# Expert tail of a transformer block: rings for routed rows and results, SyncE stores, GpSimd weight splits, five shared tiles moved

**Profiler page.** How to read it: one execution, slowest core, us unless ns; L and a number is a source line. 1 busy time by engine, 2 the same in 40 slices (tenths; PEclk the granted TensorE clock), 3 DMA queues, 4 the chain that set the end, 5 groups by cost and what they waited for, 6 DMA issues and landing times.

```text
span 1444.7 us, 19427 instructions
## 1 busy us (share of the span) xinstructions
PE 1297.4 (90%) x6024; PEld 930.4 (64%) x6024; DVE 1122.9 (78%) x2236; ACT 892.5 (62%) x1450; POOL 232.6 (16%) x221
## 2 busy tenths in 40 slices
PE   4777676899999999999999999999987999999995
PEld 2334544576666666676775676676654897888784
DVE  4956876698888887788897888888974867546678
ACT  2355565577677766667787666666665856555551
POOL 0443430000000000000000000000045001623346
PEclk9989787899999999999999999999998999999998
DMA  5000017100000000000000000100011323645635
GB/s 197 1 1 41 19 58 241 51 1 1 1 1 1 1 1 1 1 1 1 1 1 1 1 1 2 44 1 1 23 48 70 110 88 117 198 148 165 186 120 156
DMA packets 56419, 75.84 MB, mean 52 GB/s; under 512 B 8383, under 2 KB 48063, under 8 KB 56064
## 3 DMA queue, kind: packets, MB, share of 16 engines
q1 hardware_dynamic: 36030, 46.29, 9.8%
q0 software_dynamic: 6144, 16.79, 3.7%
q10 hardware_dynamic: 14146, 11.52, 2.4%
HBM read 37.27 MB, written 37.22 MB: 52 GB/s over the span
## 4 chain that ended last, share of the span: by engine, by line
PE 61%; DVE 9%; POOL 4%; issue 3%; ACT 2%; SPq 2%; DMA 2%; POOLq 0%; ACTq 0%; DVEq 0%
PE PS L1776 8%; PE PS L1705 7%; PE PS L1708 7%; PE PS L1723 6%; PE PS L1725 6%; PE PS L1724 6%; PE PS L1673 6%; PE PS L1802 4%; DVE PL L1172 3%; DVE mx L1142 3%; PE PS L1686 3%; SPq L611 2%; POOL xbuf L1497 2%; POOL y L1509 2%; PE PS L1659 2%
## 5 line engine op out<-in xcount | busy, mean ns | idle before, releaser
L755 ACT ACTIVATE PT<-PS 128x1024 f32<-128x1024 f32 x256 | 262.5, 1025 | 237.8 <-PE PS L1708 217.7
L1142 DVE TENSOR_REDUCE mx<-PS 128x1 f32<-128x512 f32 x512 | 341.2, 683 | 81.5 <-PE PS L1673 80.8
L1172 DVE TENSOR_TENSOR PL<-PT,PH 128x1024 fp32r<-128x1024 f32 x256 | 312.1, 1219 | 13.6 <-ACT PH L760 10.9
L760 ACT ACTIVATE PH<-PT 128x1024 fp32r<-128x1024 f32 x256 | 271.6, 1061 | 8.1
L1723 PE MATMUL PS<-PH,VH 128*65 128x512 f32 x512 | 230.2, 450 | 11.5 <-ACT O L770 6.9
L1725 PE MATMUL PS<-PL,VH 128*65 128x512 f32 x512 | 202.9, 396 | 0.0
L1724 PE MATMUL PS<-PH,VL 128*65 128x512 f32 x512 | 202.6, 396 | 0.0
L1673 PE MATMUL PS<-KA,Q 128*128 128x512 f32 x384 | 157.8, 420 | 8.5 <-DVE mx L1142 4.3
L1705 PE MATMUL PS<-Q,KA 128*128 128x512 f32 x384 | 127.3, 413 | 14.2 <-DMA Q<-mT 12.3
L1497 POOL DMA_INDIRECT xbuf<-nxT,slot x64 | 65.0, 1016 | 372.4 <-DVE nxT L1330 354.7
L1708 PE MATMUL PS<-Q,KB 65*128 65x512 f32 x384 | 122.4, 400 | 0.0
(11 more groups left out here) (238 smaller groups left out, 2435.4 us busy)
## 6 DMA issues: line engine op xcount, KB each, us to landing
xbuf<-xT SPq DMA_DIRECT2D x26, 384.0 KB, 4.4
xg<-xbuf SPq DMA_DIRECT2D x78, 128.0 KB
ybuf<-yo ACTq DMA_DIRECT2D x78, 128.0 KB
nxT<-in_wexp SPq DMA_DIRECT2D x9, 768.0 KB, 4.2
x<-in_x SPq DMA_DIRECT2D x8, 512.0 KB, 12.1
x_scratch<-x SPq DMA_DIRECT2D x2, 2048.0 KB, 7.4
nxT<-x_scratch SPq DMA_DIRECT2D x32, 128.0 KB, 3.3
out<-X SPq DMA_DIRECT2D x32, 128.0 KB, 2.2
```

What stands on the lines that cost most here:

```text
L755: act.activation(PT[:, gs % 2, :], PS[:, bk:bk + 2, :].rearrange("p a n -> p (a n)"), ACT.Exp, scale=0.125).then_inc(sem("pt"), 1)
L760: act.activation(PH[:, gs % 4, :], PT[:, gs % 2, :], ACT.Copy).then_inc(sem("pt_h"), 1)
L1142: dve.tensor_reduce(mx[:, qb % 2, i, c:c + 1], PS[:, k, :], AX, ALU.max).then_inc(sem("dve_out"), 1)
L1172: dve.tensor_tensor(PL[:, gs % 3, :], PT[:, gs % 2, :], phf[:, gs % 4, :], ALU.subtract).then_inc(sem("pl"), 1)
```

**Timings so far.**

| | before |
|---|---|
| median of 3 runs | 1445.41 us |
| profiled execution, its own time | 1446.51 us |
| its span | 1444.7 us |
| PE, DVE, ACT, POOL busy | 90%, 78%, 62%, 16% |
| granted TensorE clock, mean | 0.96 |
| chain that ended last: PE, DVE, POOL, DMA | 61%, 9%, 4%, 2% |

**Task.**

```python
# x: (2, 2048, 256); d = f = 256; 8 experts, top 2
def _swiglu(x, w1, w2, w3):
    return silu(x @ w1.T) * (x @ w3.T) @ w2.T
...                                   # first block; norm, attention, X = X + out
nx = _rmsnorm(X, g2)
xf = nx.reshape(-1, d)
logits = xf @ Wr.T + expert_bias
rw = softmax(logits, axis=-1)
topw, topi = top_k(rw, 2)
topw = softmax(topw, axis=-1)
combine = sum(one_hot(topi, 8) * topw[..., None], axis=1)
shared = _swiglu(xf, sW1, sW2, sW3)
h = silu(einsum('td,efd->etf', xf, eW1)) * einsum('td,efd->etf', xf, eW3)
eo = einsum('etf,edf->etd', h, eW2)
X = X + shared + einsum('te,etd->td', combine, eo)
x = x + gb * X
```

**Modification.** Routed rows get a ring of their own of eight slots (`xr`), in memory that the attention no longer needs; results get a ring of seven (`yr`) in place of three. SyncE issues the stores of results, which ScalarE issued before, and fetches routed rows nine tiles ahead of its place in the list. GpSimd splits the down half of every expert's weights (`split_down`), which VectorE did. Five shared tiles of batch 1 are placed between the routed tiles of batch 0 and of batch 1. Eight of the sixteen `norm` jobs of batch 1 move into the last attention pass, the first stretch of the tail takes 4 jobs a tile in place of 9, the router's chain gets two empty steps, and the starts and rates of the other side jobs are shifted.

```diff
+NXR = 8
+NYO = 7
+EARLY = 5
 def route_jobs(b, n):
-    return pairs([("choose", b)] * 20, n) + pairs([("count", b)] + [("place", b)] * 24, n)
+    choose = [("choose", b)] * 22
+    return (pairs(choose[:3], 3) + pairs(choose[3:16], n) + pairs(choose[16:19], 3) + pairs(choose[19:], 3)
+            + pairs([("count", b)] + [("place", b)] * 24, n))
...
         if bh == 7:
+            todo += spread(norm_jobs(1)[:4], 60, 72) + spread(norm_jobs(1)[4:8], 82, 92)
...
-TILES = ([(None, i) for i in range(NT)] + [(0, i) for i in range(NTI)] + [(1, i) for i in range(NTI)]
-         + [(None, NT + i) for i in range(NT)])
+TILES = ([(None, i) for i in range(NT)] + [(0, i) for i in range(NTI)] + [(None, NT + i) for i in range(EARLY)]
+         + [(1, i) for i in range(NTI)] + [(None, NT + i) for i in range(EARLY, NT)])
...
-    last = [x for j, p in enumerate(proj_jobs(7, 3)) for x in (norm[j], p)] + norm[4:]
-    side = [(-2, 9, last),
-            (2, 2, [j for ex in range(NE) for j in split_jobs(ex)]),
-            (2, 2.5, rlog_jobs(1)),
-            (22, 1, route_jobs(1, 5) + scatter_jobs(1)),
-            (NT + NTI + 3, 0.5, combine_jobs(0)),
-            (NT + 2 * NTI + 1, 1, combine_jobs(1))]
+    last = [x for j, p in enumerate(proj_jobs(7, 3)) for x in (norm[8 + j], p)] + norm[12:]
+    side = [(-2, 4, last),
+            (2, 2.2, [j for ex in range(NE) for j in split_jobs(ex)]),
+            (3, 2.5, rlog_jobs(1)),
+            (24, 1, route_jobs(1, 5) + scatter_jobs(1)),
+            (NT + NTI + 3, 0.45, combine_jobs(0)),
+            (NT + 2 * NTI + EARLY + 1, 1, combine_jobs(1))]
...
# SyncE
         def fetch(s):
...
-            q = s % NXG
-            experts_free(w)
-            if s >= NXG:
-                w.wait_ge(sem("tx"), s - NXG + 1)
+            keys_free(w)
+            if nth[s] % NXR >= 4:
+                w.wait_ge(sem("w_up"), 2 * (NE + 1))
+                w.wait_ge(sem("w_down"), NE + 1)
+            x_free(w, s)
...
-            sp.dma_start(xg[:, q, :], xbuf[g][i * P:i * P + P, :]).then_inc(sem(f"d_xg{q}"), 16)
+            sp.dma_start(x_slot(s), xbuf[g][i * P:i * P + P, :]).then_inc(sem(f"d_xr{nth[s] % NXR}"), 16)
+
+        def store(s):
+            g, i = TILES[s]
+            if g is None:
+                return
+            r = nth[s] % NYO
+            w.wait_ge(sem("yo"), nth[s] + 1)
+            sp.dma_start(ybuf[g][i * P:i * P + P, :], yr[r]).then_inc(sem(f"d_y{r}"), 16)
...
         for s in range(-2, NTL + 2):
-            if 2 <= s + 4 < NTL:
-                fetch(s + 4)
+            if 0 <= s - 2 < NTL:
+                store(s - 2)
+            if s == NT - 6:
+                for t in range(4):
+                    fetch(NT + t)
+            if s == NT - 2:
+                for t in range(4):
+                    fetch(NT + 4 + t)
+            if NT - 2 < s and s + 9 < NTL:
+                fetch(s + 9)
...
# ScalarE
         def down(s):
...
-            act.activation(yo[:, r, :], PS[:, 5 + s % 2, 0:256], ACT.Copy).then_inc(sem("yo"), 1)
-            w.wait_ge(sem("yo"), k + 1)
-            act.dma_start(ybuf[g][i * P:i * P + P, :], yo[:, r, :]).then_inc(sem(f"d_y{r}"), 16)
+            act.activation(yr[r], PS[:, 5 + s % 2, 0:256], ACT.Copy).then_inc(sem("yo"), 1)
...
# VectorE: split_down is taken out; GpSimd:
+        def split_down(ex):
+            k = order.index(ex)
+            hi, lo = (wsh, wsl) if ex == NE else (wh[:, ex, :, :], wl[:, ex, :, :])
+            w.wait_ge(sem("w_hi"), 3 * k + 3)
+            after_last("w_down")
+            pool.tensor_tensor(lo[:, :, 512:768], wst[:, k % 2, :, 512:768], hi[:, :, 512:768].bitcast(F32),
+                               ALU.subtract).then_inc(sem("w_down"), 1)
```

More of the change, by code:

```diff
@@ L403, in _build @@
     wst = nxT[:, :, :].rearrange("p c n -> p (c n)")[:, 0:4 * 768].rearrange("p (s c n) -> p s c n", s=2, c=2)
+    rest = nxT[:, :, :].rearrange("p c n -> p (c n)")[:, 0:12 * D].rearrange("p (s d) -> p s d", d=D)
+    late = W[0][:, 1, :, 2 * 768:2 * 768 + 2 * D].rearrange("p c (s d) -> p c s d", d=D)
+    xr = [late[:, 0, 0, :], late[:, 0, 1, :], late[:, 1, 0, :], late[:, 1, 1, :]] + [rest[:, i, :] for i in range(4)]
+    yr = [yo[:, i, :] for i in range(3)] + [rest[:, 4 + i, :] for i in range(4)]
     wsh = KA0[:, 0:2 * 768].rearrange("p (c n) -> p c n", c=2)
@@ L504, in stored, with x_slot, x_free @@
     def stored(b, r):
-        return sum(k % 3 == r for k in range(NTI * (b + 1)))
-    def fetched(s):
-        return sum(t <= s and t % NXG == s % NXG for t in routed)
+        return sum(k % NYO == r for k in range(NTI * (b + 1)))
+    def x_slot(s):
+        return xg[:, nth[s] % NXG, :] if TILES[s][0] is None else xr[nth[s] % NXR]
+    def x_free(w, s):
+        ring, n = (shared, NXG) if TILES[s][0] is None else (routed, NXR)
+        if nth[s] >= n:
+            w.wait_ge(sem("tx"), ring[nth[s] - n] + 1)
     def added_by_pool(n):
@@ L553, in load_w @@
             if k >= 2:
-                w.wait_ge(sem("w_lo"), 3 * (k - 1))
+                w.wait_ge(sem("w_up"), 2 * (k - 1))
+                w.wait_ge(sem("w_down"), k - 1)
             sp.dma_start(wst[:, k % 2, :, :], I["wexp"].rearrange("e (c p) n -> e p c n", p=P)[ex]).then_inc(
@@ L797, in chooser @@
         def chooser(b):
-            for step in range(20):
+            for step in range(22):
                 if step == 2:
@@ L801, in chooser @@
                     act.activation(r_q[:, :, :], r_l[:, :, :], ACT.Exp).then_inc(sem("r_exp"), 1)
-                if step == 17:
+                if step == 18:
                     w.wait_ge(sem("r_gap"), b + 1)
@@ L831, in fetch @@
             w.wait_ge(sem("rs"), i // NT + 1)
-            if s >= NXG:
-                w.wait_ge(sem("tx"), s - NXG + 1)
-            act.activation(xg[:, s % NXG, :], X2[:, i, :], ACT.Copy, scale=rs2[:, i:i + 1]).then_inc(sem("xg"), 1)
+            x_free(w, s)
+            act.activation(x_slot(s), X2[:, i, :], ACT.Copy, scale=rs2[:, i:i + 1]).then_inc(sem("xg"), 1)
         def split_x(s):
@@ L860, in down @@
                 return
-            k, r = nth[s], nth[s] % 3
+            k, r = nth[s], nth[s] % NYO
             w.wait_ge(sem("down"), s + 1)
-            if k >= 3:
-                w.wait_ge(sem(f"d_y{r}"), 16 * (k // 3))
-            act.activation(yo[:, r, :], PS[:, 5 + s % 2, 0:256], ACT.Copy).then_inc(sem("yo"), 1)
-            w.wait_ge(sem("yo"), k + 1)
-            act.dma_start(ybuf[g][i * P:i * P + P, :], yo[:, r, :]).then_inc(sem(f"d_y{r}"), 16)
+            if k >= NYO:
+                w.wait_ge(sem(f"d_y{r}"), 16 * (k // NYO))
+            if r >= 3:
+                w.wait_ge(sem("w_up"), 2 * (NE + 1))
+                w.wait_ge(sem("w_down"), NE + 1)
+            act.activation(yr[r], PS[:, 5 + s % 2, 0:256], ACT.Copy).then_inc(sem("yo"), 1)
         act.dma_start(tri[:, :, :], I["tri"]).then_inc(sem("d_tri"), 16)
@@ L1203, in chooser @@
             yield
+            yield
             w.wait_ge(sem("r_exp"), b + 1)
@@ L1337, in split_up @@
             dve.scalar_tensor_tensor(lo[:, dc, 0:512], wst[:, k % 2, dc, 0:512], g2c[:, dc:dc + 1],
[L1338 to L1345, removed]
+                                     hi[:, dc, 0:512].bitcast(F32), ALU.mult, ALU.subtract).then_inc(sem("w_up"), 1)
         def split_x(s):
@@ L1405, in _ @@
                 "rl_scale": rl_scale, "rl_mm": rl_mm, "choose": choose, "count": count, "place": place,
-                "scatter": scatter, "split_up": split_up, "split_down": split_down, "finish": finish}
+                "scatter": scatter, "split_up": split_up, "finish": finish}
         run(work, FRONT)
@@ L1503, in gather @@
             experts_free(w)
-            for r in range(3):
+            for r in range(NYO):
                 w.wait_ge(sem(f"d_y{r}"), 16 * stored(b, r))
@@ L1527, in _ @@
         work = {"add_bias": add_bias, "dots": dots, "shift2": shift2, "minus_one": minus_one, "k_mm": k_mm,
-                "q_hi": q_hi, "scatter": scatter, "gather": gather, "finish": finish}
+                "q_hi": q_hi, "scatter": scatter, "split_down": split_down, "gather": gather, "finish": finish}
         run(work, FRONT)
@@ L1751, in split_x @@
         def split_x(s):
-            g, q = TILES[s][0], s % NXG
-            if g is None:
+            if TILES[s][0] is None:
                 w.wait_ge(sem("xg"), nth[s] + 1)
             else:
-                w.wait_ge(sem(f"d_xg{q}"), 16 * fetched(s))
+                w.wait_ge(sem(f"d_xr{nth[s] % NXR}"), 16 * (nth[s] // NXR + 1))
             if s:
@@ L1759, in split_x @@
             for dc in range(2):
-                mm = pe.transpose(PS[:, 0, dc * P:dc * P + P], xg[:, q, dc * P:dc * P + P], ident[:, :])
+                mm = pe.transpose(PS[:, 0, dc * P:dc * P + P], x_slot(s)[:, dc * P:dc * P + P], ident[:, :])
             mm.then_inc(sem("tx"), 1)
@@ L1770, in up @@
             w.wait_ge(sem("xl"), s + 1)
```

(3 more changed lines are left out.)

**Predicted.** The prediction took the tail, its 110 tiles paced by TensorE, to bound the end, which hangs on the last routed tile. Its sum was 1445.4 - 15 - 3 + 12.7 - 2 = 1438 us, range 1429 to 1449 us.

**Effect.** Run time went up by 0.77%.

| | before | after |
|---|---|---|
| median | 1445.62 us (10 runs) | 1457.43 us (10 runs) |
| ratio to before, 95% interval | | 1.0077 (1.0063 to 1.0091) |
| profiled execution, its own time | 1446.51 us | 1458.38 us |
| its span | 1444.7 us | 1456.3 us |

What follows compares the result with a forecast made beforehand.

Steps and rivals of the forecast that it cites:

- The cost of the five tiles: Tail: five shared tiles ahead of batch 1's routed ones move the last routed tile back 12.7 us, counting fully.
- about 15 us: Tail up to the last routed tile: gain expected from about 17 us of slow first tiles, router's chain and fetch waits.
- 3 us for an earlier first tile: Start of the tail: its first tile was expected earlier, a gain of 3 us.
- TensorE's own work for the router: Tail, router of batch 1: some 14 us of the about 31 us lost, estimated to stay.
- The fetch waits: Tail: transposes waiting for fetched row tiles; fetching eight tiles ahead removes them, about 8 us if only they go.
- the other side: Whole kernel: only fetch waits go, splits or stores give some back, 12.7 us win: 1450 us; slower by over 0.5%: 0.16.
- The slow first tiles: Start of the tail: part of the about 17 us attacked; eight norm jobs leave these tiles.
- The router's stretch: Tail, batch 1's router: some 14 us of TensorE's work stays; VectorE loses a third of the weight splits.
- The router's chain: Tail, on VectorE and ScalarE: part of the about 17 us attacked, through fewer weight splits and no stores there.
- The longer lead: Tail: rows fetched eight tiles ahead, one of the means to the gain of about 15 us.
- I expect these 66 us to shrink by some 2 us: Last routed tile's start to span's end: 2 us shorter, as batch 0's sums no longer run into batch 1's.
- GpSimd [...] gathers tile after tile behind VectorE's sum: End of the kernel, within the 66 us: GpSimd waits for the last stores, then gathers behind VectorE's sum.

**Why the prediction was wrong.**

The prediction said 1438 us (1429 to 1449), with even odds for a gain of over 0.5%. The kernel went from 1445.6 to 1457.4 us. The main cause is the move of five shared tiles ahead of batch 1's routed ones: made alone in the kernel before, it gives 1457.8 us, and the changed kernel with the five tiles back behind the routed ones takes 1445.4 us. The last routed tile comes later by the five, and behind it stand 47 us of gathers and adds on GpSimd that only shift.

**The cost of the five tiles was named and sized rightly.** The prediction had 5 x 2.53 = 12.7 us, because the end hangs on the last routed tile. Undoing the move gave 12.0 us, and moving five more tiles cost 11.1 us. That 12.0 comes so near 12.7 is partly luck: with the tiles back, a new wait of 2.1 us came in at batch 1's first fetch, and one of 1.8 us before the first gather went away. In the changed kernel TensorE started its last tile 4.6 us earlier than before, and it was worth nothing.

**The step that failed is the term of "about 15 us" for the waits on the way to the last routed tile, with "3 us for an earlier first tile".** Measured from the first tile (tile 0) to the last routed tile, all else in the change saved 3.3 us, and the first tile came 0.3 us later. With the five tiles back in their place the whole kernel takes the time of before: a ratio of 0.9997. Against 2.53 us a tile, the profile of before has 6.8 us of loss in the first five tiles, 14.1 us between tile 5 and 32, which is the size that the prediction gave to TensorE's own work for the router, and 9.3 us between tile 67 and the last routed tile. The 15 us would have needed nearly all of the first and the last. Piece by piece:

- *The fetch waits* were given "about 8 us" in the sentence on the other side. Those of over 3 us went, for 5.4 us over 26 intervals. This is the only large gain. Part of it needs no ring: with the five tiles moved alone in the kernel before, 3.0 us of these waits went.
- *The slow first tiles* were to lose eight norm jobs. Tile 0 to 5 took 19.9 us in place of 19.5. The intervals were 6.2, 5.3, 2.0, 2.5 and 3.6 us and became 2.0, 3.4, 4.3, 2.4 and 7.7 us: the wait moved and did not shrink. The router's first scaling needs all sixteen norms, and it started at 1130.4 us after and at 1131.0 us before. TensorE stood before the transposes that read it. These are TensorE's longest waits from 1115 to 1194 us, before and after (us in total, times, longest us):

```profile
PE PS L1760 <- DVE xl L1352: 4.4, 1, 4.4
```

```profile
PE PS L1771 <- DVE nx L1219: 5.6, 3, 4.1
```

- *The router's stretch*, tile 5 to 23, took 58.7 us for 55.8. TensorE was busy in all of it before, so VectorE's relief had nothing to gain. The prediction knew of this work ("stays") but still counted on that relief. After, TensorE was idle for 1.7 us of the stretch, and it was busy for 57.0 us in place of 55.8; what the added 1.2 us are was not traced. The idle time is new, and 1.5 us of it are two waits for the router's scaling: the splits on GpSimd hold up VectorE. In the kernel after, the router's scaling (L1219) starts beside a split (L1537) and ends only with it; these are rows of VectorE's and of GpSimd's timeline:

```profile
1154.33 1.37 DVE L1219 TENSOR_SCALAR nx<-X,rs 128x256 f32<-128x256 f32 x1
```

```profile
1154.17 1.37 POOL L1537 TENSOR_TENSOR wl<-nxT,wh 128x512 fp32r<-128x512 f32 x1 [2.30 <-ACT wh L860]
```

  The scaling takes 0.34 us where no split runs, and 1.30 and 1.37 us in the two of sixteen cases where one does. Behind the one shown, TensorE's transpose waits 0.68 us; the other held TensorE up nowhere. VectorE's own splits of the up half, 0.75 us each before, are slowed in the same way, five of sixteen to 0.99 to 1.67 us. Here is their row between 1115 and 1200 us in the kernel after (ns min/median/max):

```profile
L1375 DVE SCALAR_TENSOR_TENSOR wl<-nxT,g2c,wh x16: 733/747/1673, 1126.3 to 1163.2; 128x512 fp32r<-128x512 f32 x16
```

  TensorE's other wait in this stretch, 0.78 us, is for a scaling that was queued behind such a slowed split. The Trainium skill says of this, in "SBUF — State Buffer", section "SBUF: two separate sides", that VectorE and GpSimd share a pair of ports under an exclusive lock, taken by a VectorE operation in a two-port mode or with two SBUF inputs, and that the loser waits for the whole instruction. The trace agrees in that both end within 0.2 us of each other, in both cases; in which mode the scaling ran, no run here shows. With the splits back on VectorE (and the five tiles in their old place) tile 5 to 16 took 34.8 us for 36.7 us with every scaling at 0.34 to 0.35 us and every split of the up half at 0.75 us, although VectorE then has eight operations of about 0.68 us more.
- *The router's chain*, tile 23 to 32, gave 1.3 us.
- *The longer lead* costs where it meets data that are not there. SyncE works in order, and a fetch nine tiles ahead (the prediction had eight) reaches batch 1 before its rows are scattered. With the five tiles back it stood there for 17 us with the stores behind it, and TensorE lost 2.1 us. With a lead of five tiles and the router two tiles earlier, and the five tiles in their old place, the kernel took 1442.0 us, 0.33% below before.

**"I expect these 66 us to shrink by some 2 us" failed too.** From the last routed tile's start to the end they grew, by 1.8 to 1.9 us. The last result was copied at 1396.5 us, but its store was issued only at 1399.0 us, since SyncE first waited for a sum of batch 0 and wrote it out; before, ScalarE issued it 0.4 us after the copy. So batch 0's sums, which the prediction saw out of the way of batch 1's, now ran into batch 1's last store. Here is that piece of the chain that ended last, after (L1422 ends the sum on VectorE, L617 writes it out, L602 is the store):

```profile
1398.16 0.44 DVE X L1422
1398.60 0.02 issue
1398.61 0.34 SPq L617
1398.95 0.04 issue
1399.00 0.43 SPq L602
```

**"GpSimd [...] gathers tile after tile behind VectorE's sum" had the engine right and the wait wrong.** Once the last block has begun, GpSimd waits for nobody: 32 gathers of about 0.96 us, each with 0.30 us of issue or an add after it, take 47 us in every kernel with the adds on GpSimd. With the twelve adds moved to VectorE in the changed kernel, the block shrank to 40.7 us and the time fell from 1457.4 to 1451.4 us.

The sum, as it came out: 1445.6 + 12.7 (five tiles) - 3.3 (all that was gained before the last routed tile) + 0.3 (a later first tile) + 1.9 (store, gathers and end) = 1457.2 us, for 1457.4 measured. The way that the prediction named for the other side, 1450 us, had the mechanism nearly right (only the fetch waits go, and splits and stores give some back), though the slow first tiles were not TensorE's own work, as it stood idle for 4.4 us in them; it was too cheap by 7 us, as it gave the fetch waits 8 us for 5.4 and put what is given back at nothing. Measured, that was 0.4 us in the first five tiles, 2.9 us in the router's stretch and 1.9 us from the last routed tile on, less the 1.3 us of the router's chain.

**What to carry to other kernels.**

Where a serial block of fixed length (here 47 us of gathers on one engine) hangs on a certain tile, the end moves with the time at which that tile is reached, and work taken off the busiest engine behind it does not count (TensorE's last tile came 4.6 us earlier here and the end 11.6 us later); look in the chain at what stands behind the last such tile before reordering. Of the waits ahead of it count only those that end last there: a wait that moves from one job to the next, or an engine that is relieved beside a full TensorE, was worth nothing here. An in-order queue that gets a second kind of work needs both rings and leads that fit the data's arrival: a longer lead meets missing data earlier, and all that stands behind it stops.

**What the runs showed of the hardware.**

- An elementwise operation of VectorE with one SBUF input (TENSOR_SCALAR, 128x256, 0.34 us) took up to 1.37 us beside a subtraction of GpSimd. One with two SBUF inputs (SCALAR_TENSOR_TENSOR, 128x512, 0.75 us) took up to 1.67 us. Seven operations with one of their inputs in PSUM (128x256) that overlapped such a subtraction kept their 0.41 to 0.42 us in the kernel after. The sum's multiply by `gb` on VectorE (0.42 us) likewise took 1.31 to 1.34 us in seven token tiles of the kernel after and in one of the kernel before; with the adds taken off GpSimd, not one of them took more than 0.43 us.
- GpSimd's split of 128x512 took 1.26 to 1.55 us in the tail, for 0.68 us of the same work on VectorE before.
- Issued back to back, an indirect gather of 128 rows of 1 KB took GpSimd mostly 0.95 us (0.94 to 1.22 us) and 0.30 us to the next. It landed in 3.1 us (median) in the kernel after.
